# Graph layer: one split tile of four instead of two, seven input slots instead of six, and stores and x rows issued by SyncE

**Profiler page.** The page is one execution under the profiler, slowest core; times in us unless marked ns, Lnnn a source line. Parts: engine busy times, 40 slices in busy tenths (PEclk is TensorE's granted clock), DMA queues, the critical chain, the costliest instruction groups (busy, mean ns, idle before and its releaser), DMA issues.

```text
span 1001.4 us, 10085 instructions
## 1 busy us (share of the span) xinstructions
PE 896.8 (90%) x3072; PEld 545.5 (54%) x3072; DVE 797.9 (80%) x1472; ACT 388.0 (39%) x682; POOL 618.0 (62%) x514
## 2 busy tenths in 40 slices
PE   6949999999999999989999999799997999798740
PEld 5814444666665666556665656466664666465430
DVE  4799997579796889597996989497967889389656
ACT  5951411344333543244344433253324434252322
POOL 5100022777885789487967878487957887477410
PEclk9969999999999999999999999899998999899975
DMA  9969999999999999999999999999999999999100
GB/s 207 205 162 330 282 334 320 308 313 345 322 328 285 328 336 336 307 284 337 328 335 295 333 346 331 263 312 330 319 321 260 327 322 325 271 270 245 42 11 11
DMA packets 297285, 282.02 MB, mean 282 GB/s; under 512 B 9872, under 2 KB 297232, under 8 KB 297232
## 3 DMA queue, kind: packets, MB, share of 16 engines
q10 hardware_dynamic: 152336, 141.38, 50.8%
q1 hardware_dynamic: 144896, 140.00, 50.2%
HBM read 277.15 MB, written 4.19 MB: 281 GB/s over the span
## 4 chain that ended last, share of the span: by engine, by line
PE 63%; DVE 16%; ACTq 9%; ACT 6%; POOL 2%; issue 2%; DMA 1%; DVEq 0%; POOLq 0%
PE psum L843 35%; PE psum L855 8%; PE psum L856 8%; PE psum L857 8%; DVE a_in L328 7%; ACTq L679 4%; ACTq L263 3%; ACT y L707 2%; PE psum L901 2%; POOL a_low L784 2%; ACTq L712 2%; ACT a_high L599 2%; DMA x_all<-x 1%; DVE L L418 1%; PE psum L880 1%
## 5 line engine op out<-in xcount | busy, mean ns | idle before, releaser
L784 POOL TENSOR_TENSOR a_low<-a_in,a_high 128x512 fp32r<-128x512 f32 x448 | 558.0, 1280 | 200.7 <-ACT a_high L599 199.8
L328 DVE STREAM_TRANSPOSE a_in<-a_in 128x2048 f32<-128x2048 f32 x256 | 570.7, 2281 | 8.5 <-DMA a_in<-adj 7.2
L843 PE MATMUL psum<-a_in,L 128*128 128x512 f32 x1152 | 539.9, 600 | 18.5 <-DVE L L418 14.5
L599 ACT ACTIVATE a_high<-a_in 128x1024 fp32r<-128x1024 f32 x224 | 234.7, 1059 | 390.1 <-issue 161.2
L843 PEld LDWEIGHTS psum<-a_in,L 128*128 128x128 f32 x1152 | 220.4, 193 | 211.1 <-issue 173.1
L855 PE MATMUL psum<-a_high,L_high 128*128 128x512 f32 x448 | 264.2, 590 | 37.1 <-POOL a_low L784 37.1
L856 PE MATMUL psum<-a_low,L_high 128*128 128x512 f32 x448 | 180.9, 404 | 0.0
L857 PE MATMUL psum<-a_high,L_low 128*128 128x512 f32 x448 | 179.7, 401 | 0.0
L855 PEld LDWEIGHTS psum<-a_high,L_high 128*128 128x128 f32 x448 | 85.7, 191 | 110.8 <-issue 100.0
L856 PEld LDWEIGHTS psum<-a_low,L_high 128*128 128x128 f32 x448 | 86.2, 192 | 60.0 <-issue 49.5
L857 PEld LDWEIGHTS psum<-a_high,L_low 128*128 128x128 f32 x448 | 85.7, 191 | 20.7
(11 more groups left out here) (197 smaller groups left out, 518.6 us busy)
## 6 DMA issues: line engine op xcount, KB each, us to landing
a_in<-adj SPq DMA_DIRECT2D x260, 512.0 KB, 9.9
a_in<-adj ACTq DMA_DIRECT2D x252, 512.0 KB, 12.4
x_rows<-x ACTq DMA_DIRECT2D x32, 128.0 KB, 11.8
x_all<-x SPq DMA_DIRECT2D x28, 128.0 KB, 5.2
out<-y ACTq DMA_DIRECT2D x28, 128.0 KB, 7.3
x_all<-x ACTq DMA_DIRECT2D x4, 128.0 KB, 6.4
out<-y ACTq DMA_DIRECT2D x8, 64.0 KB, 1.8
w_embed<-embed ACTq DMA_DIRECT2D x1, 64.0 KB, 2.6
```

The costliest lines, as they stand in the source:

```text
L328: v.transpose(unit, unit).then_inc(unit_turned, 1)
L599: a.activation(a_high[:, h % HIGH_SLOTS, :, :].rearrange("p i (g r) -> p g i r", r=R), a_in[slot][:, :, columns_of(at)].rearrange("p g (i ...
L784: last = g_e.tensor_tensor(a_low[slot][:, :, columns], a_in[slot][:, :, columns], rounded.bitcast(F32), ALU.subtract)
L843: last = t_e.matmul(bank, L[:, UNIT_TILES * w + i, :], a_in[slot][:, :, at + R * i:at + R * (i + 1)], start=begins and i == (SPLIT_TILES i ...
```

**Starting point.**

| | before |
|---|---|
| median of 3 runs | 996.06 us (990.91 to 1001.33) |
| the profiled execution | 1003.18 us, span 1001.4 us |
| TensorE busy | 896.8 us (90%) |
| DVE busy | 797.9 us (80%) |
| GpSimd busy | 618.0 us (62%) |
| ScalarE busy | 388.0 us (39%) |
| DMA | 282.02 MB, mean 282 GB/s |
| mean granted TensorE clock | 0.956 |

**Computes.**

```python
# x: 8192 x 128, adj: 8192 x 8192, all float32
def log_map_zero(y):
    n = _norm(y)
    return jnp.arctanh(jnp.clip(n, 0.0, MAX_TANH)) * y / n
def exp_map_zero(v):
    n = _norm(v)
    return jnp.tanh(n) * v / n
def h_mul(x, W):
    return exp_map_zero(log_map_zero(x) @ W)

h = h_add(h_mul(x, embed), embed_bias[None, :])
neigh = exp_map_zero(adj @ log_map_zero(h))
out = h_mul(jnp.concatenate((x, neigh), axis=1), layer)
out = h_add(out, layer_bias[None, :])
return _layernorm(x + out, axis=-1)
```

**Change tried.** One tile of four is split from the second pair on, and `a_in` has seven slots. SyncE issues all loads of x rows (at step 7 of the next pair) and the stores (at step 10 of the pair after), half of the last store excepted, which ScalarE issues. ScalarE rounds ahead of its hooks, not behind them, and scales the finished rows two tiles per unit over four units. Several hooks are at other units, and behind the last unit ScalarE lifts the last block before it scales the chain ahead of it.

```diff
-IN_SLOTS = 6
-SPLIT_TILES = 2
+IN_SLOTS = 7
+SPLIT_TILES = 1
-HIGH_L_AT = 14
+HIGH_L_AT = 20
-FIRST_EVEN, EVEN_PE, EVEN_ACT, LOAD_X = 30, 17, 16, 6
+FIRST_EVEN, EVEN_PE, EVEN_ACT = 30, 17, 16
+STORED = 2
-PAIR_ACT = dict(lift=0, v_tanh=7, squares=12, log=17, tanh=22, store=AHEAD + 4)
-PAIR_DVE = dict(sums=6, y=11, log_argument=16, m_norm=21, coefs=26, residual=AHEAD, variance=AHEAD + 1,
-                shift=AHEAD + 2)
-PAIR_POOL = dict(rest=28)
-SHORT_ACT = dict(lift=0, v_tanh=7, squares=10, log=13, tanh=16, store=26)
-SHORT_DVE = dict(sums=6, y=10, log_argument=13, m_norm=16, coefs=19, residual=23, variance=24, shift=25)
-LAST_X = 24
-LAST_ACT = dict(v_tanh=22, squares=25, log=27, tanh=29, store=31)
-LAST_DVE = dict(sums=21, y=24, log_argument=27, m_norm=29, coefs=31, residual=31, variance=31, shift=31)
+PAIR_ACT = dict(lift=0, v_tanh=4, squares=9, log=14, tanh=19,
+                store_0=AHEAD + 5, store_1=AHEAD + 6, store_2=AHEAD + 7, store_3=AHEAD + 8)
+PAIR_DVE = dict(sums=6, y=11, log_argument=16, m_norm=21, coefs=26, residual=AHEAD + 1, variance=AHEAD + 2,
+                shift=AHEAD + 3)
+PAIR_POOL = dict(rest=26)
+SHORT_ACT = dict(lift=0, v_tanh=4, squares=7, log=10, tanh=13, store_0=21, store_1=22, store_2=23, store_3=24)
+SHORT_DVE = dict(sums=6, y=9, log_argument=12, m_norm=15, coefs=18, residual=21, variance=22, shift=23)
+LAST_ACT = dict(v_tanh=20, squares=23, log=26, tanh=28)
+LAST_DVE = dict(sums=22, y=25, log_argument=28, m_norm=30, coefs=31, residual=31, variance=31, shift=31)
+LOAD_X, STORE = 7, 10
...
+        def load_x(eng, f):
+            wait(eng, res_made, f)
+            for q in range(QUADS):
+                eng.dma_start(x_rows[R * q:R * (q + 1), :, :], x_v[f, q]).then_inc(x_landed, DMA)
+
+        def store(eng, c, quads):
+            tiles = tiles_of(c)
+            eng.wait_ge(out_made, c + 1)
+            for q in quads:
+                eng.dma_start(out_v[tiles.start // V_TILES, q, :, tiles.start % V_TILES::tiles.step, :],
+                              y[R * q:R * (q + 1), of(tiles), :]).then_inc(stored, DMA)
...
# SyncE
+                    if m > 0 and s == LOAD_X:
+                        load_x(sp, m - 1)
+                    if m > 1 and s == STORE:
+                        store(sp, m - 2, range(QUADS))
...
+            load_x(sp, PAIRS - 1)
+            store(sp, PAIRS - 2, range(QUADS))
+            store(sp, PAIRS - 1, range(QUADS))
+            store(sp, PAIRS, QUADS_OF_SP)
...
# ScalarE
                     refills(u)
-                    run(hooks, n)
                     if u + HIGH_AHEAD in SPLITS:
                         high(u + HIGH_AHEAD)
+                    run(hooks, n)
...
-                def store():
+                def scale(part):
                     act.wait_ge(s["shift_made"], c + 1)
-                    for i, t in enumerate(tiles):
+                    for i in range(STORED * part, STORED * (part + 1)):
+                        t = tiles[i]
...
+            def tail():
+                lift_block(BLOCKS - 1)
+                for name, action in chain(PAIRS - 1):
+                    if name not in LAST_ACT:
+                        action()
...
-            schedule(blocks, first, front, chain, PAIR_ACT, SHORT_ACT, LAST_ACT, lambda: lift_block(BLOCKS - 1))
+            schedule(blocks, first, front, chain, PAIR_ACT, SHORT_ACT, LAST_ACT, tail)
+            store(act, PAIRS, QUADS_OF_ACT)
```

More of the change, by code:

```diff
@@ L60 @@
 AHEAD = 2 * PERIOD
-FIRST_EVEN, EVEN_PE, EVEN_ACT, LOAD_X = 30, 17, 16, 6
+FIRST_EVEN, EVEN_PE, EVEN_ACT = 30, 17, 16
+STORED = 2
 PAIR_PE = dict(project=1)
-PAIR_ACT = dict(lift=0, v_tanh=7, squares=12, log=17, tanh=22, store=AHEAD + 4)
-PAIR_DVE = dict(sums=6, y=11, log_argument=16, m_norm=21, coefs=26, residual=AHEAD, variance=AHEAD + 1,
-                shift=AHEAD + 2)
-PAIR_POOL = dict(rest=28)
-SHORT_ACT = dict(lift=0, v_tanh=7, squares=10, log=13, tanh=16, store=26)
-SHORT_DVE = dict(sums=6, y=10, log_argument=13, m_norm=16, coefs=19, residual=23, variance=24, shift=25)
-SHORT_POOL = dict(rest=21)
-LAST_X = 24
-LAST_ACT = dict(v_tanh=22, squares=25, log=27, tanh=29, store=31)
-LAST_DVE = dict(sums=21, y=24, log_argument=27, m_norm=29, coefs=31, residual=31, variance=31, shift=31)
+PAIR_ACT = dict(lift=0, v_tanh=4, squares=9, log=14, tanh=19,
[5 more added lines that the diff above has]
+SHORT_DVE = dict(sums=6, y=9, log_argument=12, m_norm=15, coefs=18, residual=21, variance=22, shift=23)
+SHORT_POOL = dict(rest=19)
+LAST_ACT = dict(v_tanh=20, squares=23, log=26, tanh=28)
+LAST_DVE = dict(sums=22, y=25, log_argument=28, m_norm=30, coefs=31, residual=31, variance=31, shift=31)
+LOAD_X, STORE = 7, 10
 class Numbers:
@@ L316, in _ @@
                         sp.wait_ge(x_squared, PERIOD)
+                    if m > 0 and s == LOAD_X:
+                        load_x(sp, m - 1)
+                    if m > 1 and s == STORE:
+                        store(sp, m - 2, range(QUADS))
                     wait(sp, unit_multiplied, PAIR_UNITS * m + 2 * (s - IN_SLOTS) + 2)
                     load_adj(sp, m, s, range(QUADS) if m == 0 and s < FILLED_BY_SP else QUADS_OF_SP)
+            load_x(sp, PAIRS - 1)
+            store(sp, PAIRS - 2, range(QUADS))
+            store(sp, PAIRS - 1, range(QUADS))
+            store(sp, PAIRS, QUADS_OF_SP)
+            sp.wait_ge(stored, QUADS * DMA * len(CHAINS))
         @block.vector
@@ L671, in lift_block @@
                 a.activation(squares, turned, ACT.Square).then_inc(block_copied, 1)
[L673 to L679, removed]
-            def front(m):
[L682 to L687, removed]
+            def front(m):
+                return [(FIRST_EVEN if m == 0 else EVEN_ACT, lambda: lift_block(2 * m))]
             def chain(c):
@@ L702, in squares @@
                     last.then_inc(s["y_squared"], 1)
-                def store():
+                def scale(part):
                     act.wait_ge(s["shift_made"], c + 1)
-                    for i, t in enumerate(tiles):
+                    for i in range(STORED * part, STORED * (part + 1)):
+                        t = tiles[i]
                         last = a.activation(y[:, t, :], y[:, t, :], ACT.Identity,
                                             bias=N.shift[:, i:i + 1], scale=N.scale[:, i:i + 1])
[L709 to L714, removed]
+                    if i == n - 1:
+                        last.then_inc(out_made, 1)
                 lift = (("lift", lambda: lift_block(CHAINS[c][0] + 1)),) if CHAINS[c][1] == 2 else ()
@@ L718, in chain @@
                                ("log", lambda: take_log(N, s, "log_asked", "log_taken", c)),
-                               ("tanh", lambda: take_tanh(N, s, c)), ("store", store))
+                               ("tanh", lambda: take_tanh(N, s, c))) + \
+                    tuple((f"store_{i}", lambda i=i: scale(i)) for i in range(n // STORED))
+            def tail():
[3 more added lines that the diff above has]
+                        action()
             act.dma_start(w_embed[:, 0:D], embed).then_inc(embed_in, DMA)
@@ L756, in _ @@
                       for w in range(PERIOD)]
-            schedule(blocks, first, front, chain, PAIR_ACT, SHORT_ACT, LAST_ACT, lambda: lift_block(BLOCKS - 1))
-            act.wait_ge(stored, QUADS * DMA * len(CHAINS))
+            schedule(blocks, first, front, chain, PAIR_ACT, SHORT_ACT, LAST_ACT, tail)
+            store(act, PAIRS, QUADS_OF_ACT)
         @block.gpsimd
```

**Outcome.** The edit cost 3.0% of the run time.

The changed kernel takes 1028.95 us (median of 4 runs, 1024.03 to 1030.65) against 998.69 us (4 runs, 990.91 to 1004.77) of the kernel before: ratio 1.0299, 95% interval 1.0215 to 1.0384. The profiled execution took 1028.44 us.

The account below looks back on a forecast made before the run. TensorE was taken to bound the kernel from about 182 us; stalls and extra work (-47 + 6 + 37 = -4) and the end (-5) took 996 us to about 987 us, range 975 to 1,000.

Parts of the forecast that it names:

- TensorE's extra work: In the 224 split units, splitting one tile instead of two costs TensorE 0.165 us a unit, 37 us in all.
- the end: Behind the last unit, 3.5 us of scaling and issuing leave the path and SyncE shares the last store: -5 us.
- 54 us of stalls: Lost time from 182 to 960 us, 37 us of it waits for GpSimd's remainders; nearly all should go, 6 us left.
- strongest way to the other side: In the split pairs, 25 us of stalls rather than 6 remain and the 37 us of extra work win: 1,006 us.
- The rest of the sum: Terms beside the extra work: 6 us of stalls left, chiefly in the last pair, and -5 us behind the last unit.

**Why the prediction was wrong.**

The forecast was 987 us in a range of 975 to 1,000; the change took 1,029 us.

- **Right: TensorE's extra work.** The prediction put a split tile at 0.70 us against 0.86 us for an fp32 one, 0.165 us more per unit and 37 us in 224 units. The trace of the changed kernel has 3.27 us a unit against 3.11, and an undisturbed pair of 32 units 108.3 us against 103.2, which is 36 us in seven pairs.
- **Right: the end.** Lifting the last block first and sharing the last store was to save 5 us. From the last split matmul to the end of the span it was 40.8 us before and 33.4 us after, 7.4 us less. The way was right and the size somewhat small.
- **Wrong: 54 us of stalls were to shrink to 6 by moving the issues to SyncE.** The prediction said that nearly all stalls should go, as ScalarE would round in time. The old ones mostly did: TensorE's waits for GpSimd's remainders fell from 37.1 to 10.2 us. But from the first to the last split matmul the changed kernel took 810.2 us, and the same work with x rows and stores shared by both engines took 755.8 us. So 54 us of new loss stand where some 59 us of old loss had been (777.4 us before, against 755.8 less the 37 us of extra work), and they are of another kind: DVE waits 128.0 us for adjacency data instead of 7.2 us.
- **What the step left out.** Moving the issues to SyncE stands in the sum at no cost, and nothing is said of what it does to SyncE's queue. But the transfers moved with the issues. At 108.3 us a pair the kernel needs 33.6 MB of adjacency and 1.05 MB of x rows and output per pair, 320 GB/s, and the page of the kernel before has slices of 345 and 346 GB/s. With all of the 1.05 MB on one side, SyncE's queue needs 165 GB/s and ScalarE's 155. That the sum fits is not enough: each x load and each store pushed SyncE's adjacency loads back by 4 to 9 us, and from the third split pair on they no longer caught up (20 us behind in the fourth, 35 in the seventh). Of the 56 steps from the start of the fourth split pair to the middle of the seventh, SyncE's half of the slot landed last in 55, on average 17.8 us after ScalarE's; with x rows and stores shared by both engines it was 8 of 56, and on average 2.4 us ahead.
- **Why it doesn't catch up, as far as the traces show.** An issue of 512 KB takes SyncE 3.2 us late in the run, which makes some 163 GB/s by estimate, no more than the 165 that its queue needs. Counted from the packets of the changed kernel's trace, over the microseconds from 180 to 940 us with no x or output traffic: where each queue moved 40 to 60% of the bytes, 322 GB/s (401 us); where the shares were less even, 265 GB/s (183 us, against 54 us in the kernel that shares x rows and stores); where one queue had over 90%, 207 GB/s. That a queue which is behind leaves the other one empty, and that the sum falls by it, is argued from this and not shown by a run: the kernel with x rows and stores on ScalarE alone has 154 such uneven microseconds, and its data were in time. The program adds to the lag, since ScalarE waits for the transposed unit before it rounds, and its own refills stand behind that. Its timeline in the changed kernel:

```profile
656.45 0.67 ACT L623 ACTIVATE a_high<-a_in 128x512 fp32r<-128x512 f32 x1
667.70 0.63 ACT L623 ACTIVATE a_high<-a_in 128x512 fp32r<-128x512 f32 x1 [10.57 <-DVE a_in L352]
667.70 0.86 ACTq L266 DMA_DIRECT2D a_in<-adj  x2
```

  ScalarE's half of the slot in question had landed at 641.9 us, SyncE's at 665.3, and DVE transposed it at 665.35. SyncE's late load so keeps ScalarE idle for 10.57 us, and only then does ScalarE issue its own two loads, though their slot had been free for some 7.6 us.
- **The prediction's strongest way to the other side** was that 25 us of the old stalls remain and the kernel takes 1,006 us. The side was right, the mechanism was not: the first three split pairs of the changed kernel have no stall at all, and the loss begins where adjacency data come late.
- **The rest of the sum was too careful.** With x rows and stores shared by both engines the kernel took 969.76 us, 17 us below the forecast: TensorE had no stall in the six full split pairs (108.3 us each) where 6 us had been left, and the end shrank by some 11 us where 5 had been counted.

The main cause of the measured 30 us is that SyncE alone issues the x rows and the stores, so that its queue falls behind ScalarE's. With these issues put back on ScalarE alone the kernel took 997.81 us (ratio to before 1.0005); with each engine issuing half of them, 969.76 us (ratio 0.9714); with all on SyncE but one row of 32 moved in them, 970.06 us. With TensorE's extra work taken back instead (two tiles split, six slots) it stayed at 1036.83 us. With the store merely issued later it took from 1003.62 to 1102.38 us, from which nothing follows. Split tile, seven slots, new hooks and moved issues save 30 us together against the kernel before once the two queues share the small transfers.

The Trainium skill, page "DMA: Bandwidth & Descriptors", section "Issuing engines are not separate DMA queues", says that DMAs of all issuing engines run on the same 16 DMA engines, and its "Rules for kernel authors" say that spreading DMAs over engines for bandwidth doesn't help. By that rule who issues the x rows would be nothing but a matter of issue time. This case's runs disagree in their result: the same bytes took 1,029 us with x rows and stores from SyncE alone and 970 us with them from both engines. Where one queue had over 90% of the bytes they moved 207 GB/s, against 322 where the shares were even.

What stays open is why the run with one adjacency load moved to ScalarE, with queue totals as even as when each engine issues half, still took 1,022 to 1,069 us. That its bursts were still SyncE's alone fits, but the bursts were not moved apart from the totals. It is also open where the lower rate of uneven queues arises. A third queue for x rows and stores was not tried, nor shared issues with two tiles split.

**What to carry to other kernels.**

Moving DMA issues to an idle engine moved their bytes to that engine's queue as well. Where a kernel, like this one (320 of some 345 GB/s), streams within some 7% of what both queues bring together, share each small transfer between the queues as the big ones are shared, so that they stay in step, and look at the bytes per queue and at the length of the issue instructions, not only at which engine is idle. Work out what rate the transfers need once the stalls are gone, for each queue, and not only for the sum.

**What the runs showed of the hardware.**

- An issue of 512 KB on SyncE lasted 0.31 us at least and 0.49 in the median while its loads kept up, and 3.2 us in the median when they were behind. The lengthening of issues was the first sign of trouble: from 407 to 960 us 119 of SyncE's 143 lasted over 2 us, and TensorE's first gap came at 599 us.
- The DMA row of the changed kernel's page says 9 in each of the first 38 slices, at 332 GB/s as at 240; a busy share of the DMA engines did not tell the good stretch from the bad one, the GB/s row did.
- Small waits were dear for the clock: behind stalls of 2 to 8 us TensorE was granted half its clock for 3.4 to 10.2 us, 37.5 us in all between 180 and 960 us of the changed kernel, and none in the kernel that shares x rows and stores between 70 and 940 us.
- Executions of one kernel differed by 10% with the store issued later (1003.62 to 1102.38 us), and four lay within 0.6 us with x rows and stores shared. That the lag makes the spread is not shown: with only one row of 32 moved three executions lay within 1 us and a fourth was 21 us above them.
